# Router logits of three batches in one pass with stationary weights, moved behind the last values' products, and two stores moved by a loop turn

### What does this kernel compute?

```python
xf = x.reshape(b * s, d)                              # 2048 x 256, after a layer norm
probs = jax.nn.softmax(xf @ w_router, axis=-1)        # w_router is 256 x 8
top_vals, top_idx = jax.lax.top_k(probs, TOP_K)       # TOP_K = 2
gates = top_vals / jnp.sum(top_vals, axis=-1, keepdims=True)
...
out = out + jax.nn.silu(xf @ sw1) * (xf @ sw3) @ sw2  # the shared expert, for all tokens
```

### Which lines change?

The stationary operand of batches 0 to 2's logits is now the router's weights (padded by zeros to 32 columns), the tokens move 512 at a time, and the three batches write to rows 0, 32 and 64 of one PSUM bank. ScalarE copies the result to SBUF and four transposes turn it back. All of this stands behind the last products with the values. VectorE's choice is cut into less_highest, order_weights and choose, which are placed apart; the shared expert's first pieces and the turned rows of batch 3 are placed anew. The sync engine stores the two last parts of the queries inside the turns of the first batch's loop, and waits for the stores inside the first turn of the next.

```diff
-        wr = sb("wr", [P, DC, NE])
+        wr = sb("wr", [P, DC, 32])
+        lgT = sb("lgT", [3 * 32, S])
...
-        XBANK = (0, 1, 2, 0, 1, 2, 4, 5)
+        XBANK = (0, 1, 2, 0, 1, 2, 4, 6)
...
                     load_max(n + 1, (g + 1) % NG)
+                    if isinstance(b, int) and g >= NG - DC:
+                        m = 3 * DC + g - (NG - DC)
+                        store_parts(scr_q, parts_ready, B * DC, range(m, m + 1))
                     sp.wait_ge(st_filled, 16 * (n + 1))
+                    if not isinstance(b, int):
+                        wait_stored(2 * B * DC)
                     load_queries(b + 1, g)
                     load_keys(b + 1, g)
                     load_w13(2 * b + g // 2, g % 2)
             load_behind(0)
-            store_parts(scr_q, parts_ready, B * DC, range(3 * DC, B * DC))
-            wait_stored(2 * B * DC)
...
             for g in range(NG):
-                at = {EXP_AT - 1: [lambda: exp_logits(0, 0, NT - QT)]} if g == NG - 1 else {}
-                cross_group((B - 1) * NG + g, g < NG - 1, at)
+                cross_group((B - 1) * NG + g, g < NG - 1)
+            act.wait_ge(lgT_filled, 1)
+            nc.scalar.activation(lgT[:, :], ps[0:3 * 32, 5, :], ACT.Copy).then_inc(lgT_ready, 1)
+            exp_logits(0, 0, NT - QT)
...
-            silus(0, range(2))
+            silus(0, range(1))
             exp_logits(1, NT - QT, NT)
-            silus(0, range(2, FC))
+            silus(0, range(1, FC))
...
             cross_add(B * NG - 2, B - 1, NG - 2)
-            choose(0, 0, NT - QT)
             cross_add(B * NG - 1, B - 1, NG - 1)
             dve.wait_ge(x2_ready, B * NG)
             ln_stats(dve, 2, NT - QT, NT, 2 * B + 2)
+            less_highest(0, 0, NT - QT)
             ln_rows(dve, 2, NT - QT, NT, 2 * B + 2)
+            order_weights(0, 0, NT - QT)
             for m in range(DC * (B - 1), DC * B):
                 copy_xn3T(m)
+            choose(0, NT - QT)
...
-            hidden(0, range(2))
-            choose(1, NT - QT, NT)
+            less_highest(1, NT - QT, NT)
+            hidden(0, range(1))
+            order_weights(1, NT - QT, NT)
+            choose(NT - QT, NT)
...
-            hidden(0, range(2, 3))
+            hidden(0, range(1, 2))
             dve.wait_ge(counts_filled, 1)
...
+            hidden(0, range(2, 3))
             then(nc.vector.tensor_tensor(slot_e[:, :, :], in_tile, run[:, 0, 7:7 + NT, :], ALU.add))
...
+            def logits_rows():
+                for c in range(DC):
+                    for b in range(B - 1):
+                        mm = nc.tensor.matmul(ps[32 * b:32 * b + 32, 5, :], wr[:, c, :], xnT[:, c, b * S:(b + 1) * S],
+                                              start=(c == 0), stop=(c == DC - 1), skip_group_check=True)
+                mm.then_inc(lgT_filled, 1)
+            def turn_logits():
+                pe.wait_ge(lgT_ready, 1)
+                for t in range(QT):
+                    mm = nc.tensor.transpose(ps[:, 5, t * 96:(t + 1) * 96], lgT[:, t * P:(t + 1) * P], ident[0:96, 0:96])
+                mm.then_inc(logits_filled, 1)
...
-                if i == 7:
-                    pe.wait_ge(wr_loaded, 16)
-                    pe.wait_ge(xn3T_ready, DC * (B - 1))
-                    logits(0, 0, NT - QT)
...
             cross_values(B * NG - 1, B - 1, NG - 1, QT - 1, 1)
+            pe.wait_ge(wr_loaded, 16)
+            pe.wait_ge(xn3T_ready, DC * (B - 1))
+            logits_rows()
             pe.wait_ge(xoT_ready, B * NG)
             pe.wait_ge(x2_ready, B * NG - 1)
             turn_sums(B * NG - 1)
...
+            turn_logits()
             pe.wait_ge(shared_loaded, 48)
-            pe.wait_ge(xn3T_ready, DC * (B - 1))
-            pe.wait_ge(e_ready, 1)
-            shared_hidden(0, range(2))
+            shared_hidden(0, range(1))
             pe.wait_ge(xn_ready, 3 * NT)
-            pe.wait_ge(ex_ready, 16 * B * NG)
+            pe.wait_ge(xoT_ready, B * NG)
             for m in range(DC * (B - 1), DC * B):
                 turn_rows3(m)
+            shared_piece(0, 1, 0)
             pe.wait_ge(xn3T_ready, B * DC)
             pe.wait_ge(x2_ready, B * NG)
-            logits(1, NT - QT, NT)
+            logits(NT - QT, NT)
+            shared_piece(0, 1, 1)
...
-            shared_hidden(0, range(2, 3))
+            shared_piece(0, 2, 0)
             pe.wait_ge(sel_ready, 2)
...
             nc.tensor.matmul(ps[:, 6, P:2 * P], ones[:], chosen, start=True, stop=True).then_inc(counts_filled, 1)
+            shared_piece(0, 2, 1)
             shared_hidden(0, range(3, FC))
```

More of the change, by code:

```diff
@@ L48 @@
 EPS = 1e-5
-EXP_AT = 15
 AHEAD = 14
@@ L235, in decoder_layer @@
         wr_loaded, logits_filled, route = sem("wr_loaded"), sem("logits_filled"), sem("route")
+        wr_zeroed, lgT_filled, lgT_ready = sem("wr_zeroed"), sem("lgT_filled"), sem("lgT_ready")
         e_ready, exp_e_ready, counts_filled, sel_ready = sem("e_ready"), sem("exp_e_ready"), sem("counts_filled"), sem("sel_ready")
@@ L465, in _ @@
                     load_w13(e, which)
-            sp.dma_start(wr[:, :, :], w_router.rearrange("(c p) e -> p c e", p=P)).then_inc(wr_loaded, 16)
+            sp.wait_ge(wr_zeroed, 1)
+            sp.dma_start(wr[:, :, 0:NE], w_router.rearrange("(c p) e -> p c e", p=P)).then_inc(wr_loaded, 16)
             sp.wait_ge(vp_ready, QT * B)
@@ L547, in _ @@
             nc.gpsimd.memset(ones[:], 1.0).then_inc(route_consts_ready, 1)
+            nc.gpsimd.memset(wr[:], 0.0).then_inc(wr_zeroed, 1)
             nc.gpsimd.memset(run[:], 0.0).then_inc(route_consts_ready, 1)
@@ L1007, in then, with less_highest, order_weights @@
                 dve.wait_ge(route, steps[0])
-            def choose(k, t0, t1):
-                nt = t1 - t0
+            def less_highest(k, t0, t1):
+                nt, x = t1 - t0, (32, NE)[k]
+                nb = nt // QT
                 dve.wait_ge(logits_filled, k + 1)
[L1013 to L1016, removed]
+                logits = ps[:, (5, 7)[k], 0:nt * x].rearrange("p (t b x) -> p b t x", t=QT, b=nb)[:, :, :, 0:NE]
+                highest = lmax[:, t0:t1].rearrange("p (b t) -> p b t", b=nb)
+                then(nc.vector.tensor_reduce(highest, logits, AXX, ALU.max))
+                nc.vector.tensor_tensor(lg[:, t0:t1, :].rearrange("p (b t) e -> p b t e", b=nb), logits,
+                                        highest.unsqueeze(3).to_broadcast([P, nb, QT, NE]), ALU.subtract).then_inc(e_ready, 1)
+            def order_weights(k, t0, t1):
                 dve.wait_ge(exp_e_ready, k + 1)
@@ L1020, in choose @@
                 then(last)
+            def choose(t0, t1):
+                nt = t1 - t0
                 for t in range(t0, t1):
@@ L1492, in turn_rows3, with logits @@
                 turn(pe, xn, m // DC, m % DC, XBANK[m], turned)
-            def logits(k, t0, t1):
+            def logits_rows():
[9 more added lines that the diff above has]
+                mm.then_inc(logits_filled, 1)
+            def logits(t0, t1):
                 for t in range(t0, t1):
                     for c in range(DC):
-                        o = ps[:, (3, 7)[k], (t - t0) * NE:(t - t0 + 1) * NE]
-                        mm = nc.tensor.matmul(o, xnT[:, c, t * P:(t + 1) * P], wr[:, c, :], start=(c == 0), stop=(c == DC - 1))
+                        o = ps[:, 7, (t - t0) * NE:(t - t0 + 1) * NE]
+                        mm = nc.tensor.matmul(o, xnT[:, c, t * P:(t + 1) * P], wr[:, c, 0:NE], start=(c == 0), stop=(c == DC - 1))
                 mm.then_inc(logits_filled, 1)
@@ L1519, in _, with shared_piece @@
             turn_sums(B * NG - 1)
+            def shared_piece(b, m, i):
+                u = b * FC + m
+                if u >= 2 and i == 0:
+                    pe.wait_ge(h_ready, u - 1)
+                for c in range(DC):
+                    mm = nc.tensor.matmul(ps[:, 2 * (m % 2) + i, :], (wa, wb)[i][:, c, m * P:(m + 1) * P], xnT[:, c, b * S:(b + 1) * S],
+                                          start=(c == 0), stop=(c == DC - 1))
+                if i:
+                    mm.then_inc(h_filled, 1)
             def shared_hidden(b, ms=range(FC)):
                 for m in ms:
[L1523 to L1530, removed]
+                    for i in range(2):
+                        shared_piece(b, m, i)
+            turn_logits()
             pe.wait_ge(shared_loaded, 48)
-            pe.wait_ge(xn3T_ready, DC * (B - 1))
-            pe.wait_ge(e_ready, 1)
-            shared_hidden(0, range(2))
+            shared_hidden(0, range(1))
             pe.wait_ge(xn_ready, 3 * NT)
-            pe.wait_ge(ex_ready, 16 * B * NG)
+            pe.wait_ge(xoT_ready, B * NG)
             for m in range(DC * (B - 1), DC * B):
                 turn_rows3(m)
+            shared_piece(0, 1, 0)
             pe.wait_ge(xn3T_ready, B * DC)
             pe.wait_ge(x2_ready, B * NG)
-            logits(1, NT - QT, NT)
+            logits(NT - QT, NT)
```

(1 more changed line is left out.)

### What does the profiler show before the change?

The page is one execution under the profiler, slowest core; times in us unless marked ns, Lnnn a source line. Parts: engine busy times, 40 slices in busy tenths (PEclk is TensorE's granted clock), DMA queues, the critical chain, the costliest instruction groups (busy, mean ns, idle before and its releaser), DMA issues.

```text
span 932.6 us, 17862 instructions
## 1 busy us (share of the span) xinstructions
PE 894.4 (96%) x6302; PEld 529.7 (57%) x6303; DVE 525.8 (56%) x929; ACT 413.3 (44%) x1096; POOL 213.4 (23%) x256
## 2 busy tenths in 40 slices
PE   5999999999999998999999999899999999999997
PEld 3676776677767665333333333555556666666654
DVE  6556666666677987887888896451122222222225
ACT  2755445545445445676777777111112222222220
POOL 1645511221125334021000000027311111111120
PEclk9999999999999999999999999799999999999999
DMA  8931130000003101244244314332311111111107
GB/s 247 227 83 41 52 90 6 17 6 17 7 1 79 34 27 36 59 112 125 83 114 113 80 36 160 103 108 102 76 40 45 45 45 39 44 40 45 45 24 275
DMA packets 71461, 68.23 MB, mean 73 GB/s; under 512 B 15986, under 2 KB 62482, under 8 KB 71410
## 3 DMA queue, kind: packets, MB, share of 16 engines
q1 hardware_dynamic: 68002, 58.20, 22.4%
q0 software_dynamic: 3408, 9.34, 2.8%
HBM read 44.48 MB, written 22.88 MB: 72 GB/s over the span
## 4 chain that ended last, share of the span: by engine, by line
PE 81%; DVE 8%; issue 3%; POOL 3%; DMA 2%; ACT 1%; SPq 1%; POOLq 0%; ACTq 0%; DVEq 0%
PE ps L1590 15%; PE ps L1604 7%; PE ps L1301 6%; PE ps L1287 6%; PE ps L1193 6%; PE ps L1177 6%; PE ps L1184 5%; PE ps L1246 5%; PE ps L1269 5%; PE ps L1234 3%; POOL xsort L657 3%; PE ps L1212 3%; PE ps L1221 3%; PE ps L1528 2%; DVE xnm L886 2%
## 5 line engine op out<-in xcount | busy, mean ns | idle before, releaser
L886 DVE TENSOR_REDUCE xnm<-ps 128x2 f32<-128x1024 f32 x128 | 153.9, 1221 | 31.6 <-PE ps L1269 31.1
L760 ACT ACTIVATE region_b<-ps 128x512 f32<-128x512 f32 x256 | 146.8, 594 | 51.3 <-PE ps L1287 48.0
L1590 PE MATMUL ps<-region_a,xn 128*128 x312 | 143.9, 604 | 0.1
L685 ACT ACTIVATE region_a<-ps,nmax 128x128 f32<-128x128 f32 x256 | 90.7, 367 | 83.0 <-DVE nmax L853 82.9
L570 POOL TENSOR_TENSOR region_a<-region_a,rinv 128x512 f32<-128x512 f32 x64 | 66.5, 1039 | 197.2 <-DVE rinv L859 197.2
L1111 DVE TENSOR_TENSOR region_b<-region_b,ps 128x512 f32<-128x512 f32 x39 | 26.8, 688 | 137.8 <-ACT region_b L819 137.8
L1287 PE MATMUL ps<-region_b 98*128 98x512 bf16 x256 | 96.7, 387 | 3.6 <-DMA region_b<-xmT 2.1
L1590 PEld LDWEIGHTS ps<-region_a,xn 128*128 128x128 f32 x312 | 56.1, 189 | 61.1 <-issue 58.5
L663 POOL DMA_INDIRECT ydst<-xn,dest x39 | 37.8, 969 | 207.3 <-ACT xn L825 207.3
L1301 PE MATMUL ps<-region_b 128*32 128x256 f32 x1024 | 82.9, 397 | 1.4 <-ACT region_b L760 1.4
L819 ACT ACTIVATE region_b<-ps 128x512 f32<-128x512 f32 x39 | 23.3, 597 | 135.9 <-PE ps L1590 135.9
(11 more groups left out here) (139 smaller groups left out, 1206.2 us busy)
## 6 DMA issues: line engine op xcount, KB each, us to landing
region_a<-in_L_ffn_w_dram SPq DMA_DIRECT2D x16, 512.0 KB, 3.5
region_b<-scr_k SPq DMA_DIRECT2D x96, 64.0 KB, 2.4
xsort<-zrow SPq DMA_DIRECT2D x1, 4992.0 KB, 22.1
xn<-xsort SPq DMA_DIRECT2D x39, 128.0 KB, 2.0
region_b<-in_L_ffn_w_dram SPq DMA_DIRECT2D x8, 512.0 KB, 7.8
region_a<-ydst SPq DMA_DIRECT2D x8, 512.0 KB, 7.8
region_a<-in_L_attn_w_qkv_dram SPq DMA_DIRECT2D x16, 192.0 KB, 2.9
scr_k<-region_a SPq DMA_DIRECT2D x24, 128.0 KB
```

The lines of the kernel that those rows point to most:

```text
L685: nc.scalar.activation(pr[:, b % 2, h, t, :], ps[:, SCORES + h, t * P:(t + 1) * P], ACT.Exp, bias=nmax[:, b % 2, j:j + 1], accum_out=rsum[ ...
L760: nc.scalar.activation(ex[:, k % 2, h, :], ps[:, 4 + u % 2, :], ACT.Exp).then_inc(ex_ready, 1)
L886: nc.vector.tensor_reduce(xnm[:, par, h, 2 * q2:2 * q2 + 2], ps[:, bank:bank + 2, :], AXX, ALU.max, negate=True).then_inc(nmax_ready, 1)
L1590: mm = nc.tensor.matmul(ps[:, bank, :], xgT[:, par, c, :], we[:, c, :], start=(c == 0), stop=(c == DC - 1))
```

### How fast was the old version?

| | before |
|---|---|
| time, median of 3 runs (lowest to highest) | 934.1 us (930.79 to 934.21) |
| the profiled execution's own time | 934.39 us |
| its span | 932.6 us |
| PE busy | 894.4 us (96%) |
| VectorE busy | 525.8 us (56%) |
| ScalarE busy | 413.3 us (44%) |
| GpSimd busy | 213.4 us (23%) |
| granted TensorE clock, mean | 0.987 |
| share of the chain that ended last | PE 81%, DVE 8%, issue 3%, POOL 3%, DMA 2%, ACT 1%, SPq 1% |

### Faster or slower?

Run time went down by 1.5%.

The changed kernel takes 918.61 us (median of 4 runs, 916.19 to 922.64) against 933.1 us before (4 runs, 930.79 to 934.21): ratio 0.9849, 95% interval 0.9827 to 0.9871, or 14.5 us less.

The account below looks back on a forecast made before the run. TensorE was taken to bound the kernel; 5.9 (products) + 1.4 (wait) - 1.7 (new idling) + 3 (clock) = 8.6 us, plus net 1 for the stores, gave 9.6 us: 924.5 us, range 919.5 to 930.

Parts of the forecast that it names:

- the clock that returns: Last group: of 6.8 us of full speed lost to the low granted clock, perhaps half returns; 3 us in the sum.
- TensorE's waits: Last group: the 1.44 us wait before the value products goes; some 1.7 us idle comes before the last rows' transposes.
- the 1 us forecast for the stores: Second batch's start: the 2.13 us wait goes, a later maxima load may give back 1 us; net 1 us gained.
- Three batches should cost as one: Batches 0 to 2's logits: 32-column products overlap four at a time; twelve records take 1.7 us, 2.2 with transposes.
- the 6.8 us named: Last group: about 6.8 us of full speed lost before the change, with the granted clock at 0.66 over 20 us.
- several short waits stay: Last group: the reason given for only perhaps half of the 6.8 us of lost clock returning.
- The 5.9 us for the products themselves: Last group's logits: 2.2 us with transposes in place of 8.06 us for 48 narrow records; 5.9 us saved.
- that 1.44 us goes and 1.70 comes: Last group: the value products' 1.44 us late start goes; TensorE idles an estimated 1.7 us before the last rows' transposes.
- move along and don't eat the gain: GpSimd's scatters, level with the shared expert (0.17 us wait), shift as the slots come earlier by about the gain or more.
- the earlier load of the maxima would be late: Before the second batch: a store waiting for its parts pushes the maxima load by about 1.5 us, perhaps costing 1 us.

### Why the gain was larger than forecast

The main cause of the 14.5 us: the granted TensorE clock no longer falls from 2.4 to 1.2 GHz around the router's logits. In the stretch that the change rebuilds, from the last products with the values to the first expert tile (84.77 us before, 71.42 after), the profiled execution of the kernel before lost 8.6 us of full speed to two falls of the clock, and that of the changed kernel none. Of the 13.35 us by which that stretch shrank, the clock gives about 7.5, shorter waits of TensorE 2.55, and less work 3.3. The granted clock of whole executions agrees: 0.983 to 0.991 (median 0.987) in 18 runs of the kernel before, 0.992 to 1.000 (median 0.996) in the four of the changed one. From these medians an estimate: 933.1 x 0.013 = 12.1 us lost before and 918.6 x 0.004 = 3.7 after, so some 8.4 of the 14.5 us are clock, wherever in the kernel it was lost.

Neither half of the logits' change does it alone. With the old narrow records at the new place the kernel took 927.3 us; with the wide records at the old place, 928.0 us; with both, 918.6 us. The runs of the kernel before beside the two halves had a median of 934.2 us. Each half takes 6 to 7 us, and both take the whole. Two things bring the clock down here. One is 48 records of 8 moving columns: at either place, and with or without waits around them, it fell 2.5 to 3 us after they began, at the new place with TensorE busy 12.00 of 12.00 us, and none of the six runs there had a clock above 0.993. The other is several waits in a row: with wide records at the old place (0.31, 0.69, 1.45 and 0.72 us between short products) the clock fell behind them, 1.7 us lost. That is shown less firmly, by one trace with it and one without the 1.45 us wait, where this fall was gone.

The Trainium skill, in "TensorE: Matmul & The Clock Gate", section "HAM oscillation — how this bites in real kernels", puts such falls down to waits of TensorE for its operands. The run with wide records at the old place agrees that a fall follows waits, at 0.72 over 6 us, and there no wait was longer than 1.45 us; the narrow records brought the clock down with no wait at all, at 0.57 over 12 us, and there the measurement decides. The section "What's actually happening" has two levels, 1.2 and 2.4 GHz, and the traces agree: stretches of 2 us inside a fall show 0.50, outside it 1.00.

Two terms of the sum failed, both by their size: the clock that returns (3 us forecast, 7.5 measured) and TensorE's waits (a loss of 0.3 us forecast, a gain of 2.55 measured). Part of the first miss had been booked under the products, so net of that the waits were the larger one. The two make 4.7 us, less the 1 us forecast for the stores, which did not show: 3.7 of the 4.9 us between the forecast gain of 9.6 and the measured 14.5.

Point by point:

- "Three batches should cost as one": right. Twelve wide records took 1.89 us, where one after the other they would take 12 x 0.43 = 5.2. The Trainium skill, same page, section "Why this matters for your kernels", gives small products in separate column groups 2.38 times the speed for three tiles of 512 columns; here it was 5.2 / 1.89 = 2.8 times, with the 5.2 an estimate; the measurement decides.
- "Of the lost clock perhaps half returns", 3 us: this step failed. In the profiled execution all of it returned, and it was more than the 6.8 us named, since a second fall at 610 us (1.7 us) lay outside the 20 us that the forecast had looked at. The forecast argued that several short waits stay. They went, and one new wait of 1.70 us came; behind it the clock stayed at 1.00. That may be luck in part, since behind other single waits of 1.63 and 1.85 us it fell.
- The 5.9 us for the products themselves took the 8.06 us of the 48 records at their face, though they ran partly at the low clock: at full clock the work saved is 3.3 us, and the other 2.6 are clock, part of which was counted again in the 3 us. Work and clock together were forecast at 8.9 us and came to 10.8, so 1.9 us of the miss are theirs.
- The waits: that 1.44 us goes and 1.70 comes was forecast, a loss of 0.3 us. This step failed too. The wait of 1.70 us came as estimated, for the rows of batch 3, but five other waits (0.30, 0.72, 0.94, 0.68 and 0.17 us) went as well, so the waits gave 2.55, and 2.8 us of the miss are theirs. It was readable ahead: they stand in the same timeline.
- GpSimd's scatters "move along and don't eat the gain": right. They begin 15.0 us earlier, TensorE's expert tiles 14.4 us earlier.
- The stores, 1 us net: about nothing that shows. The wait for the row maxima at the second batch's start moved from 439 us (2.13 us) to 425 us (1.85 us), with a fall of the clock behind it in both profiled executions (0.72 over 6 us, 1.7 us lost). With the stores alone put back the kernel took 920.1 us, and the interval of that run is too wide (9 us) to tell it from 918.6. The forecast had seen that the earlier load of the maxima would be late, but let it cost half of what it cost.

The two profiles' spans differ by 17.1 us, more than the medians' 14.5: 1.0 us lies ahead of the stretch and 2.7 behind it. Of the 2.7 the clock explains up to 1.7: the kernel before has one more fall in its last 12.6 us (0.86), where the changed one stays at 1.00. That part is the same in both, and with the stores alone put back the profiled execution fell there too, so it is not shown to come from the change. Falls also came and went where the kernels do not differ: between 382 and 392 us the clock fell in one execution each of the narrow records at the new place and the wide ones at the old (3.4 us lost), and not in the two compared here. Single executions of one kernel here differ by 6 us and more.

What stays open: why the clock falls behind one wait and not behind another. The wait for the maxima stands in all eight profiled executions, of 1.45 to 2.13 us; behind 2.13, 1.85 and 1.63 us the clock fell, behind 1.82 us and the four shorter ones it stayed at 1.00. And batch 3's logits, 16 narrow records behind a wait of 0.94 us, are followed by a fall in the kernel before, in that with wide records at the old place, and in both of these with ScalarE's last exponential put first; but not in the changed kernel nor in that with narrow records at the new place. In these two, four wide records fill that wait, between the turned rows and the logits. That this prevents the fall was not tried alone; and with the 48 narrow records of the kernel before split into three runs of 16 there was no such fall either, in spite of a wait of 0.95 us.

### What carries over to other kernels?

A product with few moving columns costs its own time and may cost the clock for many microseconds behind it, even while TensorE shows as busy: look at the granted clock in stretches of 2 us around each run of small records, and swap the operands so that the long side moves. A price read from a record at the low clock is nearly twice the price at full clock (16 narrow records took 1.95 us at 1.00 and 3.44 us mostly at 0.50); divide before you add a term for the clock. When waits are taken away, add up all of them, and read on to the next one: with the wide records at the old place, an earlier exponential took away a wait of 1.45 us and the fall behind it, and a longer fall came 10 us later. Here only narrow records and waits removed together kept the clock up through this stretch. And one trace shows one execution: compare the granted clock of all runs before you call a fall a property of the kernel.

### What was new about the hardware?

- The clock fell while TensorE was busy without a break: 0.57 over 12 us behind 48 records of 8 columns, none idle.
- One wait for a transfer, in a stretch otherwise dense, was followed by a fall of 1.7 us (0.72 over 6 us) behind 1.63, 1.85 and 2.13 us, and by none behind 1.45, 1.53, 1.69 and 1.82 us, nor behind one of 1.70 us at 589 to 591 us (1.00 throughout). Its length alone does not decide.
- The kernel before with its 48 narrow records in three runs of 16 took the same median time (ratio 0.9998), although the number of narrow records in a row was a third.
